# Two heads per step in the row halves of the array, in two of four attention layers

### What is the reference?

```python
# first layer (L0), B=8, H=16, D=16, 512 positions
q = einsum('oi,bil->bol', Wq, x); k = ...(Wk, ctx); v = ...(Wv, ctx)      # split in 16 heads of 16
attn = softmax(einsum('bhdi,bhdj->bhij', q, k) * 16 ** -0.5)
out = einsum('bhij,bhdj->bhdi', attn, v).reshape(B, 256, 512)
x = einsum('oi,bil->bol', Wo, out) + bo[None, :, None] + x
# second layer (L1): two cross attentions and an MLP
# third layer (L2), same shapes, with biases and a mask over the keys
attn = softmax(where(mask, einsum('bhqd,bhdk->bhqk', q * scale, k), -inf))
mean = einsum('bhqk,bhkd->bhqd', attn, v)
ex2 = einsum('bhqk,bhkd->bhqd', attn, v * v)
std = sqrt(relu(ex2 - mean * mean))
x = (instance_norm(x, mask) * std + mean) * mask
# fourth layer (L3): 16 heads of 32 over 256 tokens
```

### Which lines change?

A new function, `pair_layer`, computes the first and the third layer; the fourth keeps `head_layer`, and the second layer is as it was. The slots are written out without a loop. A unit is two heads of one tile, one in rows 0 to 63 and one in rows 64 to 127 of the array, each with 48 stacked rows (and the mask's and maxima's); its two products go to the two banks of one pair, and one reduction or exponential takes both. Three such pairs are shared by S and E in turn; G and O have one bank each. The high part of q and k is written to HBM twice, so that a stack is one transfer of 48 rows. In the first layer the 16 output rows of each head are brought together through HBM, which halves the output product; in the third the weighing takes two heads at a time with 33 columns, that hold v, its square and a one, in place of the product with ones. The writes of the parts move from ScalarE's queue to SyncE's, and element-wise work at the end of a batch of the third layer moves in part from VectorE to GpSimd.

```diff
--- before.py
+++ after.py
+def pair_layer(nc, io, kind, src, dst):
...
+    HEADS, D, NT, CH, KT = 16, 16, 512, 4, 2
+    OUTW = HEADS * D
+    HP = HEADS // 2
+    UNITS = 32
+    STACK = 3 * D
+    K_MAX = STACK + 1 if l2 else STACK
+    ROWS = K_MAX + 2
+    SCALE = 1.0 / float(np.sqrt(D))
+    RING = 3
+    NP = 5 if l2 else 6
+    OG = 8 if l2 else 4
+    LAST = BATCHES * UNITS
+
...
+    PIECES = [((1,), "m1", 0), ((2, 4), "q0", 2), ((6, 8), "k0", 2), ((10, 12), "q1", 2), ((14, 16), "k1", 2), ((18,), "m0", 1),
+              ((20, 21), "v0", 1), ((23, 24), "v1", 1)]
+    if not l2:
+        PIECES += [((26, 27), "y0", -1), ((29, 30), "y1", -1)]
+    FIRST = ["q0", "k0", "q1", "k1"]
+    TILE = {"q0": 0, "q1": 1, "k0": 2, "k1": 3}
+    RANK = {"q0": 0, "k0": 1, "q1": 2, "k1": 3}
+    DUP = {"q": ((0, "hi"), (1, "hi"), (2, "lo")), "k": ((0, "hi"), (2, "hi"), (1, "lo"))}
+
+    def exists(b):
...
+    pair_uses = []
+    for n in range(-1, BATCHES):
+        for u in range(UNITS):
+            if exists(n + 1):
+                pair_uses.append(("S", n + 1, u))
+            if exists(n):
+                pair_uses.append(("E", n, u))
+    ring_at = {p: i for i, p in enumerate(pair_uses)}
...
+    def s_unit(u):
+        return u // 4, u % 4
+
+    def e_unit(u):
+        if l2:
+            return u // 4, u % 4
+        g, ch, i = u // 8, u % 8 // 2, u % 2
+        return 2 * g + i, ch
...
+        qs = [sb(f"qs{i}", [P, HP, NT], F32R) for i in range(2)]
+        ks = [sb(f"ks{i}", [P, HP, NT], F32R) for i in range(2)]
+        vb = [sb(f"vb{i}", [P, CH, HEADS, 34 if l2 else 32]) for i in range(2)]
+        pT = sb("pT", [P, NP, 2, NT])
+        ring = [c.enter_context(nc.psum_tensor(f"{kind}_R{i}", [P, 2, 512], F32)) for i in range(RING)]
+        G, O = (c.enter_context(nc.psum_tensor(f"{kind}_{n}", [P, 512], F32)) for n in "GO")
...
+        parts = dram("parts", (2, 2, 2, 3, D, 8, NT))
...
+        def ring_wait(eng, what, b, u):
+
+            i = ring_at[what, b, u]
+            if i >= RING:
+                before, pb, pu = pair_uses[i - RING]
+                eng.wait_ge(maxed if before == "S" else expd, UNITS * pb + pu + 1)
+            return ring[i % RING]
...
+            def part(what, b):
+
+                if exists(b):
+                    j, t, i = TILE[what], "qk".index(what[0]), int(what[1])
+                    sp.wait_ge(lo_put, 4 * b + RANK[what] + 1)
+                    for blk, of in DUP[what[0]]:
+                        d = parts[b % 2, t, i, blk].rearrange("d h n -> (d h) n")
+                        sp.dma_start(d, (hi if of == "hi" else lo)[:, j, :].bitcast(F32)).then_inc(written[j], 16)
+
...
+                    for t, into, j in ((0, qs, half), (1, ks, 2 + half)):
+                        sp.wait_ge(written[j], 48 * (b + 1))
+                        for s in range(2):
+                            view = parts[d, t, half].rearrange("b d (r s) n -> s (b d) r n", s=2)[s]
+                            sp.dma_start(into[d][64 * s:64 * s + STACK, hp, :].bitcast(F32), view).then_inc(stacked[half], 16)
...
+            def o_rows_out(b, half):
+                if exists(b):
+                    sp.wait_ge(o_moved, OG * b + OG // 2 * (half + 1))
+                    ge(sp, att_in, 64 * b)
+                    if l2:
+                        for s in range(2):
+                            sp.dma_start(o_scr[:, 4 * half:4 * half + 4, s, :], oT[b % 2][64 * s:64 * s + 32, 4 * half:4 * half + 4, :]).then_inc(o_out, 16)
+                    else:
+                        for g in (2 * half, 2 * half + 1):
+                            sp.dma_start(o_scr[:, g, :], oT[b % 2][:, g, :]).then_inc(o_out, 16)
...
+                        ge(sp, y_raw, 2 * b)
+                        for g in range(4):
+                            view = o_scr.rearrange("(j e) g n -> g e j n", e=32)[g, 0:D]
+                            sp.dma_start(att[64 * (g % 2):64 * (g % 2) + 64, g // 2, :], view).then_inc(att_in, 16)
...
+            def score(b, u):
+                if u % 16 == 0:
+                    pe.wait_ge(stacked[u // 16], 16 * STACKS * (b + 1))
+                hp, qt = s_unit(u)
+                bank = ring_wait(pe, "S", b, u)
+                for s in range(2):
+                    r = slice(64 * s, 64 * s + K_MAX)
+                    mm = pe.matmul(bank[:, s, :], qs[b % 2][r, hp, qt * P:(qt + 1) * P], ks[b % 2][r, hp, :], start=True, stop=True,
+                                   tile_position=(64 * s, 0))
+                mm.then_inc(scored1, 1)
+
+            def score_turned(b, u):
+                if u % 16 == 0:
+                    pe.wait_ge(max_in[u // 16], 32 * (b + 1))
+                hp, ch = e_unit(u)
+                bank = ring_wait(pe, "E", b, u)
+                for s in range(2):
+                    r = slice(64 * s, 64 * s + ROWS)
+                    mm = pe.matmul(bank[:, s, :], ks[b % 2][r, hp, ch * P:(ch + 1) * P], qs[b % 2][r, hp, :], start=True, stop=True,
+                                   tile_position=(64 * s, 0))
+                mm.then_inc(scored2, 1)
+
...
+            def weigh_four(b, t):
+                g, ch = t // CH, t % CH
+                k = UNITS * b + 2 * t
...
+                for j in range(4):
+                    mm = pe.matmul(O[32 * j:32 * j + 32, :], vb[b % 2][:, ch, 4 * g + j, :], pT[:, (k + j // 2) % NP, j % 2, :],
+                                   start=ch == 0, stop=ch == CH - 1, tile_position=(0, 32 * j))
+                mm.then_inc(weighed, 2)
...
+            def weigh_two(b, u):
+                hp, ch = e_unit(u)
+                k = UNITS * b + u
...
+                for s in range(2):
+                    h = 2 * hp + s
+                    mm = pe.matmul(O[64 * s:64 * s + 33, :], vb[b % 2][:, ch, h, 0:33], pT[:, k % NP, s, :],
+                                   start=ch == 0, stop=ch == CH - 1, tile_position=(0, 64 * s))
+                mm.then_inc(weighed, 1)
...
+            for n in range(-1, BATCHES + 1):
+                for u in range(UNITS):
+                    if exists(n + 1):
+                        score(n + 1, u)
+                    if exists(n):
+                        score_turned(n, u)
+                    for at, what, m in pieces_of(n):
+                        for part, after in enumerate(at):
+                            if after == u:
+                                piece(what, m, part, len(at))
+                    k = UNITS * n + u
+                    if l2 and 0 <= k - 2 < LAST:
+                        weigh_two((k - 2) // UNITS, (k - 2) % UNITS)
+                    if not l2 and u % 2 == 1 and 0 <= k - 3 < LAST:
+                        weigh_four((k - 3) // UNITS, (k - 3) % UNITS // 2)
+
...
+                        act.activation(pT[:, k % NP, :, :], ring[ring_at["E", n, u] % RING][:, :, :], ACT.Exp, scale=SCALE).then_inc(expd, 1)
...
+                        dve.wait_ge(scored1, UNITS * (n + 1) + u + 1)
+                        hp, qt = s_unit(u)
+                        dve.tensor_reduce(nmax[:, hp // 4, hp % 4, :, qt], ring[ring_at["S", n + 1, u] % RING][:, :, :], AX.X, ALU.max, negate=True)\
+                           .then_inc(maxed, 1)
...
+            def join(b):
+                pool.wait_ge(att_in, 64 * (b + 1))
+                pool.wait_ge(rinv_in, 16 * RINVS * (b + 1))
+                if l2:
+                    for w in range(2):
+                        pool.tensor_tensor(moments[:, :, w, :], moments[:, :, w, :], rinv[:, :, :], ALU.mult)\
+                            .then_inc(normed, 1)
+                else:
+                    pool.tensor_tensor(att[:, :, :], att[:, :, :], rinv[:, :, :], ALU.mult).then_inc(normed, 1)
+
...
+                    pool.wait_ge(normed, 2 * (b + 1))
+                    pool.tensor_tensor(sq[:, :, :], moments[:, :, 0, :], moments[:, :, 0, :], ALU.mult).then_inc(mean_sq, 1)
+                    pool.wait_ge(mean_sq, b + 1)
+                    pool.tensor_tensor(y[:, :, :], moments[:, :, 1, :], sq[:, :, :], ALU.subtract).then_inc(var_raw, 1)
+                    pool.wait_ge(x_normed, 2 * (b + 1))
+                    pool.wait_ge(roots, 2 * (b + 1))
+                    pool.tensor_tensor(y[:, :, :], x_res[:, :, :], sq[:, :, :], ALU.mult).then_inc(scaled, 1)
+                    pool.wait_ge(scaled, b + 1)
+                    pool.tensor_tensor(y[:, :, :], y[:, :, :], moments[:, :, 0, :], ALU.add).then_inc(shifted, 1)
+                    pool.wait_ge(shifted, b + 1)
+                    pool.tensor_tensor(y[:, :, :], y[:, :, :], keep[:, :].unsqueeze(1).to_broadcast([P, 2, 512]), ALU.mult).then_inc(y_put, 1)
+
...
         with nc.cleanup_on_exit():
-            head_layer(nc, io, "l0", io["x"], x1)
+            pair_layer(nc, io, "l0", io["x"], x1)
         layer1(nc, io, x1, x2, ctx_stats)
         with nc.cleanup_on_exit():
-            head_layer(nc, io, "l2", x2, x3)
+            pair_layer(nc, io, "l2", x2, x3)
         with nc.cleanup_on_exit():
```

451 lines of the change are left out of this document (added).

### What did one profiled run look like?

How to read it: one execution, slowest core, us unless ns; L and a number is a source line. 1 busy time by engine, 2 the same in 40 slices (tenths; PEclk the granted TensorE clock), 3 DMA queues, 4 the chain that set the end, 5 groups by cost and what they waited for, 6 DMA issues and landing times. The chain is left out here.

```text
span 4601.9 us, 66509 instructions
## 1 busy us (share of the span) xinstructions
PE 4109.4 (89%) x20896; PEld 2911.4 (63%) x20896; DVE 2423.0 (53%) x5377; ACT 1648.7 (36%) x3517; POOL 618.7 (13%) x304
## 2 busy tenths in 40 slices
PE   6999968999899997969999899979699989938997
PEld 3444426888788885858888788868444444316664
DVE  6665616555555555455555555563366666423331
ACT  1555543333332223223232333332035555523332
POOL 2000002111121112211111211122200000010000
PEclk8999988999999998989999899989779999969998
DMA  7555622110110101021110111011345665546663
GB/s 139 110 124 112 127 66 87 41 35 27 44 38 25 41 25 48 28 95 42 41 41 5 60 41 41 25 39 37 92 82 119 140 131 123 118 130 141 159 162 98
DMA packets 260736, 354.57 MB, mean 77 GB/s; under 512 B 36052, under 2 KB 145780, under 8 KB 259912
## 3 DMA queue, kind: packets, MB, share of 16 engines
q1 hardware_dynamic: 220200, 295.20, 27.5%
q10 hardware_dynamic: 40320, 56.64, 3.6%
HBM read 267.26 MB, written 84.46 MB: 76 GB/s over the span
## 5 line engine op out<-in xcount | busy, mean ns | idle before, releaser
L702 DVE TENSOR_REDUCE l_nmax<-l_S 128x1 f32<-128x512 f32 (+1 forms) x1152 | 757.5, 686 | 638.7 <-PE l_S L477 631.5
L562 ACT ACTIVATE l_pT<-l_E 128x512 f32<-128x512 f32 x1152 | 642.3, 596 | 664.1 <-PE l_E L487 597.3
L477 PE MATMUL l_S<-l_ks,l_qs 96*128 96x512 f32 (+2 forms) x1280 | 635.4, 519 | 121.8 <-DMA l_ks<-l_parts 68.2
L1186 ACT ACTIVATE l_probs<-l_S,l_nmax 128x257 f32<-128x257 f32 x512 | 244.4, 477 | 1066.3 <-DVE l_nmax L1293 1066.3
L477 PEld LDWEIGHTS l_S<-l_ks,l_qs 97*128 97x128 f32 (+1 forms) x1280 | 248.8, 199 | 472.4 <-DVE l_nmax L702 290.7
L487 PE MATMUL l_E<-l_qs,l_ks 99*128 99x512 f32 (+1 forms) x1280 | 472.8, 391 | 30.4 <-ACT l_pT L562 27.6
L750 POOL TENSOR_TENSOR l_oT<-l_oT,l_rinv 128x512 f32<-128x512 f32 (+1 forms) x96 | 105.0, 1094 | 1780.1 <-DMA l_rinv<-l_sums_by_head 1780.1
L1293 DVE TENSOR_REDUCE l_nmax<-l_S 128x1 f32<-128x257 f32 x512 | 214.6, 419 | 244.6 <-PE l_S L1116 241.5
L487 PEld LDWEIGHTS l_E<-l_qs,l_ks 99*128 99x128 f32 x1280 | 235.1, 193 | 156.1 <-issue 125.3
L457 PE MATMUL l_O<-l_pT,l_vb 128*32 128x512 f32 (+1 forms) x2560 | 320.6, 573 | 9.9 <-ACT l_oT L576 7.6
L1116 PE MATMUL l_S<-l_k,l_q 128*128 128x257 f32 x1024 | 306.0, 380 | 3.7 <-DVE l_q L1275 3.7
(11 more groups left out here) (179 smaller groups left out, 7959.9 us busy)
## 6 DMA issues: line engine op xcount, KB each, us to landing
l_parts<-l_hi ACTq DMA_DIRECT2D x108, 256.0 KB, 2.5
l_parts<-l_lo ACTq DMA_DIRECT2D x108, 256.0 KB, 3.2
l_qs<-l_parts SPq DMA_DIRECT2D x204, 128.0 KB
l_ks<-l_parts SPq DMA_DIRECT2D x204, 128.0 KB
l_rinv<-l_sums_by_head SPq DMA_DIRECT2D x256, 64.0 KB, 2.1
l_raw_wk<-in_L_xattn_wk_dram SPq DMA_DIRECT2D x32, 512.0 KB, 6.1
l_raw_wv<-in_L_xattn_wv_dram SPq DMA_DIRECT2D x32, 512.0 KB, 7.0
l_raw_wq<-in_L_xattn_wq_dram SPq DMA_DIRECT2D x32, 512.0 KB, 4.5
```

The lines of the kernel that those rows point to most:

```text
L477: mm = pe.matmul(S[k % 2][:, w * NT:(w + 1) * NT], qs[d][0:K_MAX, h, qt * P:(qt + 1) * P], ks[d][0:K_MAX, h // SLOTS, :], start=True, stop ...
L562: act.activation(pT[:, t % RU, W * i:W * i + W, :], E[k % 2][:, :].rearrange("p (w n) -> p w n", n=NT), ACT.Exp, scale=SCALE).then_inc(exp ...
L702: dve.tensor_reduce(nmax[:, half, col:col + W], S[k % 2][:, :].rearrange("p (w n) -> p w n", n=NT), AX.X, ALU.max, negate=True)\
L1186: act.activation(probs[:, s % 4, :], S[s % 2][:, 0:KEYS], ACT.Exp, bias=nmax[:, s % 4:s % 4 + 1], accum_out=rsum[:, s % 4:s % 4 + 1]).then ...
```

### How long did it take before?

| | |
|---|---|
| median of 3 runs | 4604.8 us (4589.03 to 4609.11) |
| span of the profiled execution | 4601.9 us |
| busy: PE, PEld, DVE, ACT, POOL | 4109.4, 2911.4, 2423.0, 1648.7, 618.7 us |
| DMA | 354.57 MB, mean 77 GB/s |
| L702 DVE, reduction of S | x1152, 686 ns each, idle before it 638.7 us, most behind PE L477 |
| L562 ACT, exponential of E | x1152, 596 ns each, idle before it 664.1 us, most behind PE L487 |
| L477 PE, S | x1280, 519 ns each |
| L487 PE, E | x1280, 391 ns each |

### Did it help?

The kernel now needs 5.3% less time.

The changed kernel takes 4359.5 us (4357.7 to 4363.5, 4 runs) where the kernel before takes 4606.5 us in the same rounds: a ratio of 0.9474, 95% interval [0.9455, 0.9493], or 247 us less. The forecast was 4370 us, 4260 to 4480.

A forecast was written before the change was run, and what follows sets the result against it. TensorE, busy nearly without a break in both head layers, was taken as the bound, VectorE next. Batches 8 x 13 + 8 x 12 = 200 us, plus some 35 us from ramps and tails: 4604.8 - 235 = 4370 us, range 4260 to 4480.

The forecast's parts named there:

- The overlap of the halves: Score and turned-score matmuls, both head layers: if row halves stream together, 42 us of pairs per batch becomes 26 us.
- The sum of the first layer: First layer's batch: 69 becomes about 56 us, counted as 13 us less in each of 8 batches.
- 16 us from the pairs: Score and turned-score pairs: 42 us per batch becomes 26 us, 16 us less at best.
- The starting rate: TensorE before the change: 306 and about 402 instructions per batch give 69 and 80 us in first and third layers.
- The unit: Two matmuls twice, 32 units per batch: 0.8 us each, from four weight loads, 0.76 us, and the streams behind them.
- The output product: First layer's output product: half its matmuls, 3 to 4 us less per batch.
- The give-back through shared banks: Three shared pairs couple TensorE with VectorE and ScalarE through waits: 4 us per batch given back.
- The transfers: Transfers grow by 25%, from a DMA share of 0.60 to about 0.9 at 56 us per batch, near a limit.
- The rival built on it: Row halves do not overlap, stacks come late: 2 to 4 us more per batch, about 4650 us; chance of slower 0.04.
- Ramps and tails: Start and end of both head layers: shorter ramp and tail give some 35 us.

### Why was the prediction right, and which of its terms were not?

**The main cause.** The kernel became 247 us faster mainly because the score and turned-score matmuls of two heads now stream at the same time in the two row halves of the array. From start to start, two of them take the 0.34 us that one took; with both in the same half they take 0.57. Without the overlap, and with everything else of the change kept, a batch at a granted clock of 1.00 took 82.1 us instead of 70.4 in the third layer, and 71.8 instead of 61.0 in the first. From these, an estimate for both layers is 8 x (11.7 + 10.8) = 180 of the 247 us. Before the change the batches took 85.0 and 73.7 us in the mean, at clocks of 0.94 to 1.00, so that per batch little is left for the rest of the change.

In whole times: with the overlap taken away in the third layer alone the kernel took 4469.7 us instead of 4359.5. That layer took 780.0 us instead of 661.1, where the old form needed 812.3. These 119 us are 68 in six batches, and 51 in the ramp (the layer up to its first once-per-batch event) and the tail (from the seventh on), where the granted clock was lower as well (0.67 instead of 0.77 in the ramp). With the overlap off in both layers the kernel took 4812.7 us, in a single run with a mean clock of 0.59 in the first layer's batches, so that time is more than the overlap's price.

**The direction and the sum.** The forecast was 200 us from the steady batches and 35 us from ramps and tails, 4370 us. Measured by an event that comes once per batch, batches gave 8 x (10.8 + 15.6) = 211 us and ramps and tails 35 us, 4359.5 us. The overlap of the halves, on which the forecast rested, is there. That the sum came within 11 us is in part luck, since several of its terms were off:

- **The sum of the first layer.** Its own terms, 16 us from the pairs and 3 to 4 from the output product less 4 given back, make 15 to 16 us per batch, and the forecast went on with 13. Measured are 10.8.
- **The starting rate.** I took 69 and 80 us per batch from counts of instructions and rates in windows; between two once-per-batch events it was 73.7 and 85.0. In the first layer the count of 306 was right, but the window of 100 us that gave the rate has 4.46 instructions per us and the six batches 4.22. In the third layer the rate of 5.0 per us was right, but the count of 402 was too low: the six batches have 2,534, or 422 each. The forecast for the end was 56 and 68 us, and 62.9 and 69.4 were measured. The differences, 13 and 12 forecast and 10.8 and 15.6 measured, came out in total, not layer by layer.
- **The unit.** I took 0.8 us for the two pairs of a unit (two heads' scores and turned scores), held by four weight loads of 0.19 us one after the other. Measured is 0.67 us: the two loads of a pair appear in 0.19 us together. That step was wrong in its mechanism, by 32 x 0.13 = 4 us per batch.
- **A term that was left out.** The steps of the projections, 16 per batch in the first layer, stand between the pairs, and each costs more than before. From a turned product over one of them and the next score to the next turned product it took, with a step of the output product, 1.33 us before (348.21 to 349.54) and 1.72 after (311.39 to 313.11):

```profile
348.21 0.40 PE L487 MATMUL l_E<-l_qs,l_ks 99*128 99x512 f32 x1
348.45 1.02 PE L442 MATMUL l_G<-l_oT,l_wo 128*128 128x512 f32 x2
348.91 0.80 PE L477 MATMUL l_S<-l_ks,l_qs 96*128 96x512 f32 x1
349.54 0.39 PE L487 MATMUL l_E<-l_qs,l_ks 99*128 99x512 f32 x1
...
311.39 0.40 PE L1151 MATMUL l_R<-l_qs,l_ks 50*128 50x512 f32 x2
311.72 1.13 PE L1129 MATMUL l_G<-l_att,l_wo 128*128 128x512 f32 x2
312.77 0.50 PE L1140 MATMUL l_R<-l_ks,l_qs 48*128 48x512 f32 x2
313.11 0.40 PE L1151 MATMUL l_R<-l_qs,l_ks 50*128 50x512 f32 x2
```

  L477 and L1140 are scores, L487 and L1151 turned scores. A score and a turned score alone take 0.66 us before and 0.67 (two heads') after, so 16 x 0.38 = 6 us per batch is an estimate of what was lost here. Why is not shown.
- **The output product.** 3 to 4 us per batch forecast, 3.3 measured: with twice the matmuls in it a batch of the first layer took 66.2 us instead of 62.9, and the kernel 4395.8.
- **The give-back through shared banks.** 4 us per batch forecast. With reductions of half the length a batch lost 2.4 us in the first layer and 1.8 in the third. That is a lower bound, since a shorter reduction still makes others wait. In the first layer turned scores wait behind reductions for 5.6 us per batch, 0.85 us at a time, and TensorE is idle for 6.6 us in all, where before it was 3.0; in the third it is 3.5 us ((415 - 393.7)/6). These waits and the dearer projections are the losses that the traces show in the first layer, which gained less than forecast although a pair was quicker than assumed. How its shortfall divides between them and a mean granted clock of 0.96 instead of 0.98 was not isolated.
- **The transfers.** I said that bytes grow by 25% and that the DMA engines' share goes to 0.9. In the first layer a full batch moved about a fifth more (10.8 MB against 8.7), in the third 4% more (11.6 against 11.1). The share stayed at 0.56 to 0.67 in the first layer's full batches, 0.55 to 0.63 before: 177 GB/s now took 0.65, where 122 GB/s had taken 0.59. So the step that failed is that the share grows with the bytes. It cost the sum nothing. The rival built on it, late stacks with row halves that do not overlap, did not come about: the halves overlap, and the share stayed far from 0.9.
- **Ramps and tails.** 35 us forecast and, by the table of the two layers, 35 measured, or 43 if the shorter sixth interval is not counted as a batch. The first layer's ramp gave 4 us, the third's 48. Of these 48, 33 are lost again without the overlap (with the lower clock in them) and 7 with narrow reductions and exponentials. With reductions of half the length each ramp became 16 to 17 us shorter, so the part of it that computes scores alone is paced by VectorE.

**What was not the main cause.** Splitting the wide reductions and exponentials again cost 14 us (4373.8 us). The unrolled slots, the 48-row transfers, the other queue and the work moved to GpSimd were in every run, also where the overlap was off. With them the third layer stayed 32 us ahead of the old form. None of them was taken away alone, so how the 32 us fall to them is open.

### What carries over to other kernels?

Where a contraction needs half of the rows or fewer and TensorE's stream sets the pace, put two independent products in the two row halves, with separate banks: a pair took 0.34 us from start to start, as one product did, weight loads included, and this beat packing two heads in 96 rows with zeros in between. Then look at the next user of the banks: the ring of three pairs left waits worth some 2 us per batch. Measure a rate between two events that come once per round, not from counts in a window.

### What did the runs show that I had not expected?

- Weight loads in different row halves overlap: two loads of 128 columns appear in 0.19 us, and in 0.29 us with both in the same half.
- With both products in one half, S and E of a unit take 1.12 us and not the 1.3 us that I had expected from twice the time of a pair.
- The granted clock can stay low under a dense stream. With both products in one half in the first layer it stood at 0.50 from 100 to 250 us and again from 550 to 600 us, with TensorE busy for 99 to 100% of the time; a stretch between, 400 to 500 us at 98%, had 1.00. With both halves in use the six batches of the same layer had a mean of 0.96, and the third layer's batches had 1.00 either way. The four times of the kernel with both products in one half of the first layer spread over 54 us, those of the changed kernel over 6. The cause was not found.
- Halving the length of the reductions, on an engine that is busy for 65% of the first layer's steady time (246 of 377 us), gave 59 us, more than half of it in the two ramps.
